# Third-layer edge scores of a graph network: query picked by one fp32 product, relation by two bf16 products, four items at a time

**Profiler page.** How to read it: one execution, slowest core, us unless ns; L and a number is a source line. 1 busy time by engine, 2 the same in 40 slices (tenths; PEclk the granted TensorE clock), 3 DMA queues, 4 the chain that set the end, 5 groups by cost and what they waited for, 6 DMA issues and landing times. The chain is left out here.

```text
span 3555.6 us, 40052 instructions
## 1 busy us (share of the span) xinstructions
PE 1935.8 (54%) x9531; PEld 1199.8 (34%) x9532; DVE 1624.2 (46%) x2691; ACT 395.2 (11%) x712; POOL 1827.2 (51%) x1786
## 2 busy tenths in 40 slices
PE   4536636553469033654365856666566455455466
PEld 2336524331346033432243322222222243243233
DVE  3159964331333055522243745566566632233248
ACT  0148810000002000000000310000000000000002
POOL 0420018777660700877687045555555577787730
PEclk8768868775679555875586865555555576586565
DMA  1434412333222464233222244344433223333311
GB/s 48 126 102 116 108 33 83 91 90 97 72 78 71 124 166 126 82 92 95 78 84 84 79 118 121 112 111 121 119 109 119 75 81 93 88 89 91 92 53 60
DMA packets 171873, 336.04 MB, mean 95 GB/s; under 512 B 38146, under 2 KB 78395, under 8 KB 171835
## 3 DMA queue, kind: packets, MB, share of 16 engines
q0 software_dynamic: 79872, 218.21, 21.2%
q1 hardware_dynamic: 91963, 117.42, 12.2%
HBM read 318.75 MB, written 16.73 MB: 94 GB/s over the span
## 5 line engine op out<-in xcount | busy, mean ns | idle before, releaser
L800 PE MATMUL ps<-arena 128*128 128x265 f32 (+2 forms) x2496 | 903.7, 520 | 784.6 <-issue 401.7
L800 PEld LDWEIGHTS ps<-arena 128*128 128x128 f32 x2496 | 593.9, 256 | 1094.1 <-issue 984.7
L627 POOL DMA_INDIRECT rows<-tab_feat,index_slot x448 | 501.0, 1118 | 620.7 <-DVE arena L1400 486.9
L627 POOL DMA_INDIRECT rows<-tab_v,index_slot x416 | 464.6, 1117 | 184.8 <-issue 132.6
L627 POOL DMA_INDIRECT rows<-tab_k,index_slot x416 | 402.6, 968 | 285.4 <-issue 208.9
L1399 DVE COPY arena<-scores 128x32 f32 (+4 forms) x156 | 30.9, 198 | 1111.0 <-DMA rows<-tab_v,index_slot 255.6
L627 POOL DMA_INDIRECT query_parts<-tab_feat,index_slot x384 | 428.5, 1116 | 144.8 <-issue 126.0
L753 PE MATMUL ps<-query_parts,arena 128*128 x1248 | 351.8, 409 | 146.4 <-issue 142.0
L729 PE MATMUL ps<-el_parts,arena 128*128 128x200 bf16 (+1 forms) x2496 | 225.2, 232 | 295.7 <-issue 127.4
L1314 DVE TENSOR_TENSOR arena<-rows,ps 128x256 f32<-128x256 f32 x416 | 168.8, 415 | 299.0 <-remote 268.1
L729 PEld LDWEIGHTS ps<-el_parts,arena 128*128 128x128 bf16 x2496 | 159.0, 108 | 312.9 <-issue 170.1
(11 more groups left out here) (200 smaller groups left out, 1809.5 us busy)
## 6 DMA issues: line engine op xcount, KB each, us to landing
arena<-rows_block_dst SPq DMA_DIRECT2D x156, 256.0 KB
arena<-rows_src_low SPq DMA_DIRECT2D x104, 256.0 KB
arena<-rows_type SPq DMA_DIRECT2D x52, 256.0 KB
rows<-tab_feat,index_slot POOLq DMA_INDIRECT x448
rows<-tab_k,index_slot POOLq DMA_INDIRECT x416
rows<-tab_v,index_slot POOLq DMA_INDIRECT x416
arena<-in_x_t SPq DMA_DIRECT2D x50, 128.0 KB, 2.2
tab_feat<-arena SPq DMA_DIRECT2D x50, 128.0 KB, 1.7
```

The source lines that it names most:

```text
L627: nc.gpsimd.indirect_dma_start(row_slots[s][:, g, :], None, table, bass.IndirectOffsetOnAxis(ap=index_slot[:, s, g:g + 1], axis=0),).then_ ...
L800: nc.tensor.matmul(ps[:, bass.ds(bs[g] & (SUM_BANKS - 1), 1), 0:width].rearrange("p a d -> p (a d)"), onehot[:, s % 2, g, :], weighted[:, ...
```

**Timings so far.**

| what | value |
|---|---|
| median of three runs | 3554.44 us |
| profiled execution, its own time / its span | 3557.31 / 3555.6 us |
| busy: PE, DVE, ACT, POOL | 54%, 46%, 11%, 51% |
| granted TensorE clock over the span | 0.655 of full speed |
| `score3`: first query product to last multiply | 2081.7 to 2808.5 us |
| clock granted in each 100 us from 2100 to 2800 | 0.50 |
| PE busy / DVE busy in 2200 to 2300 | 67.2 / 64.6 us |
| DVE one-hots of a group / reduction of a group in `score3` | 0.75 / 2.28 us |
| `node3`, the stage before (2000 to 2100): PE / DVE busy | 82.0 / 66.3 us |

**Reference program.**

```python
Q = (enh @ Wq + bq).reshape(N, H, D)      # H = 4, D = 64
K = (enh @ Wk + bk).reshape(N, H, D)
rel = rel_w[edge_relations]
mod_k = K[src] + 0.2 * rel[:, None, :]
scores = jnp.einsum('ehd,ehd->eh', Q[dst], mod_k) / D ** 0.5
```

**Change tried.** The query is kept as one fp32 table and picked by one fp32 product with an fp32 one-hot. The relation's first and second bf16 parts are stacked on 128 partitions, with the type's one-hot repeated on the upper 64, so that one product gives the sum of both parts; a second product adds the third part. ScalarE makes the one-hots. TensorE and VectorE hand over four items at a time, and VectorE's operations cover four items. In `node3` the query is written by one operation instead of split into three parts by four.

```diff
-        rel_parts = sb("rel_parts", [R, 3, R], BF16)
-        query_parts = sb("query_parts", [P, 3, BLOCKS, D], BF16)
+        query_space = sb("query_space", [P, SLOTS * GROUP * D])
+        query = query_space[:, 0:BLOCKS * D].rearrange("p (b d) -> p b d", b=BLOCKS)
+        rel_mid = sb("rel_mid", [R, R], BF16)
+        rel_stack = sb("rel_stack", [P, 2, R], BF16)
+        minus_type_no = sb("minus_type_no", [P, 1])
...
+                    sp.dma_start(rel_stack[R:P, 0, :], rel_mid[:]).then_inc(rel_in, 16)
...
# TensorE, per group
-                        for g in range(GROUP):
-                            pe.wait_ge(pair_read, u * STEP + (s * GROUP + g + 1))
-                            e = slice(g * P, (g + 1) * P)
-                            for k in range(3):
-                                part = query_parts[:, k, bass.ds(bs[g], 1), :].rearrange("p a d -> p (a d)")
-                                nc.tensor.matmul(ps[:, g, 0:D], onehot_t[:, s % 2, 1, e], part,
-                                                 start=k == 0, stop=k == 2)
-                            for k in range(3):
-                                last = nc.tensor.matmul(ps[:, g, D:D + R], onehot_t[0:R, s % 2, 0, e],
-                                                        rel_parts[:, k, :], start=k == 0, stop=k == 2)
+                        for half in range(2):
+                            pe.wait_ge(pair_read, u * (2 * SLOTS) + (2 * s + half + 1))
+                            for i in range(GROUP // 2):
+                                g = half * (GROUP // 2) + i
+                                bank, at = 2 * half + i // 2, i % 2 * D
+                                e = slice(g * P, (g + 1) * P)
+                                nc.tensor.matmul(ps[:, bank, at:at + D], query_onehot[:, s % 2, e],
+                                                 query[:, bass.ds(bs[g], 1), :].rearrange("p a d -> p (a d)"),
+                                                 start=True, stop=True)
+                                relation = ps[:, 4 + half, i * R:(i + 1) * R]
+                                nc.tensor.matmul(relation, type_onehot[:, s % 2, e], rel_stack[:, 0, :],
+                                                 start=True, stop=False)
+                                last = nc.tensor.matmul(relation, type_onehot[0:R, s % 2, e], rel_stack[0:R, 1, :],
+                                                        start=False, stop=True)
                             last.then_inc(pair_mm, 1)
...
# ScalarE, per group
+                nc.scalar.activation(type_onehot[:, z], bcast[:, z, 0], ACT.Square,
+                                     bias=minus_type_no[:]).then_inc(act_step, 1)
+                did(nc.scalar.activation(query_onehot[:, z], bcast[:, z, 1], ACT.Square, bias=minus_part_no[:]))
+                nc.scalar.activation(type_onehot[:, z], type_onehot[:, z], ACT.Relu, scale=-1.0, bias=ones[:, 0:1])
+                nc.scalar.activation(query_onehot[:, z], query_onehot[:, z], ACT.Relu, scale=-1.0,
+                                     bias=ones[:, 0:1]).then_inc(onehot_made[z], 1)
...
# VectorE, per group
+                    for half in range(2):
+                        items = slice(half * (GROUP // 2), (half + 1) * (GROUP // 2))
+                        dve.wait_ge(pair_mm, u * (2 * SLOTS) + (2 * s + half + 1))
+                        then(vec.tensor_tensor(
+                            pair_product[:, z, items, :].rearrange("p i (h d) -> p i h d", h=H3),
+                            rows[:, s, items, :].rearrange("p i (h d) -> p i h d", h=H3),
+                            ps[:, 4 + half, 0:GROUP // 2 * R].rearrange("p (i d) -> p i d", d=R).unsqueeze(2).broadcast_to(
+                                [P, GROUP // 2, H3, R]), ALU.add))
+                        all_but(0)
+                        if half:
+                            signal(slot_used[s])
+                        vec.tensor_tensor(pair_product[:, z, items, :], pair_product[:, z, items, :],
+                                          ps[:, 2 * half:2 * half + 2, :].rearrange("p q (i d) -> p (q i) d", i=2),
+                                          ALU.mult).then_inc(pair_read, 1)
+                        if half == 0 and reduce_before:
+                            reduce_scores(*reduce_before)
...
# node3, the query's copy
-                if k == 0:
-                    return vec.tensor_scalar(parts[0], got, factor, None, ALU.mult)
-                if k == 1:
-                    return vec.scalar_tensor_tensor(rest, got, factor, parts[0], ALU.mult, ALU.subtract)
...
-                    return vec.tensor_scalar(parts[1], rest, 1.0, None, ALU.mult)
-                return vec.tensor_tensor(parts[2], rest, parts[1], ALU.subtract)
+                return vec.tensor_scalar(block_of(query, t, j)[:, 0], got, factor, None, ALU.mult)
```

More of the change, by code:

```diff
@@ L142, in graph_layers @@
             "p (k d) -> p k d", k=3)
-        more_rows = query_parts[:].rearrange("p k b d -> p (k b d)").bitcast(F32)[:, 0:SLOTS * GROUP * D].rearrange(
-            "p (s g d) -> p s g d", s=SLOTS, g=GROUP)
+        more_rows = query_space[:].rearrange("p (s g d) -> p s g d", s=SLOTS, g=GROUP)
         row_slots = [rows[:, s] for s in range(SLOTS)] + [more_rows[:, s] for s in range(SLOTS)]
@@ L206, in graph_layers @@
         product = v[3].rearrange("p (s g d) -> p s g d", s=2, g=GROUP)
+        v = views(2 * GROUP * P, 2 * GROUP * P, GROUP * P, 2 * GROUP * D)
+        query_onehot = v[1].rearrange("p (s e) -> p s e", s=2)
+        type_onehot = v[2].bitcast(BF16).rearrange("p (s e) -> p s e", s=2)
+        pair_product = v[3].rearrange("p (s g d) -> p s g d", s=2, g=GROUP)
         v = views(2 * GROUP * P, 2 * GROUP * AW)
@@ L263, in graph_layers @@
         parts_made = sem("attention_term_parts_made")
+        rel_in = sem("relation_part_moved")
         stats_made = sem("row_statistics_made")
@@ L462, in score_rows @@
                 begin(sp, name, ["dve", "pe", "act"])
+                if layer == 2:
+                    sp.wait_ge(parts_made, layer + 1)
+                    sp.dma_start(rel_stack[R:P, 0, :], rel_mid[:]).then_inc(rel_in, 16)
                 flat = [rows_d[x].rearrange("i e -> (i e)") for x in (first, "block_dst")]
@@ L579, in _ @@
             did(nc.gpsimd.tensor_scalar(minus_part_no[:], part_no[:], -1.0, None, ALU.mult))
+            did(nc.gpsimd.tensor_scalar(minus_type_no[:], part_no[:], float(R), float(R), ALU.is_ge, ALU.mult))
+            did(nc.gpsimd.tensor_tensor(minus_type_no[:], minus_type_no[:], part_no[:], ALU.subtract))
             pool.sem_inc(consts, 1)
@@ L742, in pair_scores @@
                 begin(pe, name, ["dve", "act", "sp"])
+                pe.wait_ge(rel_in, 16)
                 with nc.tensor.Fori(0, TURNS) as u:
@@ L746, in pair_scores @@
                         pe.wait_ge(onehot_made[s % 2], nth(u, s) + (layer * HALF + 2))
-                        for g in range(GROUP):
-                            pe.wait_ge(pair_read, u * STEP + (s * GROUP + g + 1))
-                            e = slice(g * P, (g + 1) * P)
-                            for k in range(3):
-                                part = query_parts[:, k, bass.ds(bs[g], 1), :].rearrange("p a d -> p (a d)")
-                                nc.tensor.matmul(ps[:, g, 0:D], onehot_t[:, s % 2, 1, e], part,
-                                                 start=k == 0, stop=k == 2)
-                            for k in range(3):
-                                last = nc.tensor.matmul(ps[:, g, D:D + R], onehot_t[0:R, s % 2, 0, e],
-                                                        rel_parts[:, k, :], start=k == 0, stop=k == 2)
+                        for half in range(2):
[12 more added lines that the diff above has]
+                                                        start=False, stop=True)
                             last.then_inc(pair_mm, 1)
-                pe.wait_ge(pair_mm, ITEMS)
+                pe.wait_ge(pair_mm, 2 * GROUPS)
                 end()
@@ L982, in _, with onehots @@
             begin(act, "score1", ["dve", "pe"])
-            def onehots(u, s, first=False):
+            def onehots(to, layer, u, s, freed=None):
                 z = s % 2
[L986 to L991, removed]
+                act.wait_ge(bcast_in[z], nth(u, s) * 32 + 32 * (layer * HALF + 1))
+                if freed:
+                    act.wait_ge(*freed)
+                did(nc.scalar.activation(to[:, z], bcast[:, z], ACT.Square, bias=minus_part_no[:]))
+                nc.scalar.activation(to[:, z], to[:, z], ACT.Relu, scale=-1.0,
                                      bias=ones[:, 0:1]).then_inc(onehot_made[z], 1)
             for s in range(SLOTS):
-                onehots(0, s, first=s < 2)
+                onehots(onehot_t, 0, 0, s, (score_mm[s % 2], 1) if s >= 2 else None)
             with nc.scalar.Fori(0, TURNS - 1) as u:
@@ L998, in _ @@
                 for s in range(SLOTS):
```

(87 more changed lines are left out.)

**Estimate beforehand.** TensorE, with its late instruction stream, was taken to bound the third layer's scores. Late issue 85 us less, `node3` 0 to 8 us less and about 4 us of added cost summed to about -86 us: 3468 us, range 3400 to 3550.

**Effect.** New time over old: 1.0031, so close to no change.

The changed kernel took 3563.46 us (median of 42 runs, 3535.56 to 3583.75), the kernel before 3553.39 us (42 runs). The ratio is 1.0031, 95% interval 1.0018 to 1.0044: slower by 0.3%, some 10 us, where 86 us less had been forecast.

A forecast was written before the change was run, and what follows sets the result against it.

The forecast's parts named there:

- if the late-issue time follows the count: Third layer's scores: TensorE's "issue" idle, 0.60 us an item, falls with its instruction count by 0.2 us an item, 85 us.
- GpSimd is not the limit: Third layer's scores: 293 gathers keep GpSimd busy 283.8 of 500 us, and part of its idle time awaits a free slot.
- The gapless pace: TensorE's item-after-item pace in the third layer's scores stays near 1.05 us: fp32 query 0.85, relation an estimated 0.2.
- only leaves it room: VectorE in the third layer's scores sheds the one-hots and merges its calls; no time was counted for this.
- `node3` was forecast at 0 to 8 us: `node3` loses vector work, but TensorE bounds it, so the gain is 0 to 8 us.
- way to the other side: Third layer's scores: fixed-length spells stay, fp32 costs 0.15 us an item more, fours make engines wait: +50 us, 3605 us.

**Why the prediction was wrong.**

**The main cause.** The stage is paced by the loop of GpSimd's gathers and not by the products. Two groups' gathers are issued in one burst of about 20 us; products that TensorE makes late in a burst reach VectorE only about its end; only then is a slot given back and the next burst begun, some 7 us later. This cycle takes 27.15 us before and 27.57 us after: the change left the burst at 20 us and the end of the wait about the burst's end. That gathers set it is shown by leaving them out: the changed kernel's stage fell from 744.4 to 583.6 us, the old kernel's from 734.4 to 435.3 us. That the hand-back of the slot sets it is shown by moving one VectorE operation of 2.28 us behind it: with no work removed the kernel took 3455.52 us against 3498.63 us of the kernel before on the same chip, ratio 0.9876; the change as made had 1.0031, on the first chip.

**The step that failed: "if the late-issue time follows the count" of TensorE instructions.** The prediction took the gaps marked "issue" for TensorE's own instruction stream running late, and let them shrink with the number of instructions, 85 us. In the old kernel without gathers the same products, as many, ran without a gap. The late issue did shrink after the change, from 178 to 15.5 us in 500 us, and nothing was gained: the wait moved to VectorE, whose idle time in the same stretch rose from 196.7 to 234.8 us.

**"GpSimd is not the limit" was wrong too.** The prediction argued that its gathers were busy only 283.8 of 500 us, and read its waits for a slot as slack. With the 0.30 us between two gathers a burst fills 20 us of each cycle of 27, and the waits are a link of the loop: the slot waits for VectorE, VectorE for products that reach it late while GpSimd gathers. An engine busy for 57% can be the pace when its idle time is the answer to its own bursts.

**The gapless pace, forecast at 1.05 us an item, was mis-sized.** It measured 1.37 us: the query 1.02 us instead of 0.85, the relation 0.35 instead of 0.2. The 0.85 was scaled from fp32 items at a mixed clock; at the granted clock of 0.50, the lower of the two levels, which held through the stage before and after, an fp32 product takes 1.02 us from its start to the next (2310.94 to 2311.96), four times the 0.25 us of one bf16 product of as many columns (three took 0.75 us, 2317.77 to 2318.52, in the kernel before). The Trainium skill, FP8 and Floating Point Precision, section TensorE Precision Notes, has true fp32 take four passes through the array; the trace agrees, with 1.02 us against 0.25. The longer product did not decide the outcome: with the query picked by one bf16 product, TensorE's busy time fell by 343 us and the stage by 21 us.

**VectorE's merged calls were put at nothing, "only leaves it room", without a look at their order.** The change set the head sums of the group before ahead of the hand-back, where the old kernel has them behind it. With them put back behind it the stage took 692.1 us instead of 744.4 us, and the kernel was 43 us faster than the kernel before, half of the forecast gain. So the order cost about 52 us and turned a gain into a loss. Where the 43 us come from, merged calls or fewer TensorE instructions, no run separates. `node3` was forecast at 0 to 8 us and gave nothing (93.6 and 93.3 us of products).

**Why slower by 0.3% and not even.** The stage is 10 us longer. In one cycle of each trace the old kernel's next burst began 4.74 us after VectorE's wait ended (2336.14 to 2340.88), the changed one's 6.67 us after it (2305.59 to 2312.26); over the 19 cycles of each trace the means are 6.3 and 7.2 us. A cycle 0.42 us longer, 26 times, is 11 us. That the order of the head sums is worth more than that is shown by the run that moved them, 52 us of the stage; which savings made up for the rest is not shown. The prediction's way to the other side had fixed spells that stay and engines that wait for each other when they hand over by fours. The wait stayed, but of the 50 us of cost 10 came.

**What to carry to other kernels.**

Before pricing a wait that the profile gives to nobody ("issue", "remote"), lay the timelines of all engines over one cycle and ask with whose work it begins and ends; here it ended with GpSimd's bursts, on whichever engine it was shown. When a loop of buffers joins two engines, its period is the burst plus the way from release to hand-back, and an instruction standing ahead of the hand-back costs about its whole length in every period (2.28 us here, 52 us over the stage), while a large saving elsewhere gives little: 343 us less of TensorE's work gave 21 us. A run with the suspected transfer left out gives the floor of the compute side at once: 435.3 us before, 583.6 us after.

**What the runs showed of the hardware.**

While GpSimd issues a burst of indirect gathers, products that TensorE finishes in the burst's second half can reach other engines late. After the change both halves of a group stood recorded as ended, at 2295.32 and 2300.79, in a burst from 2282.89 to 2302.67; the semaphore on which VectorE awaits the first half and ScalarE both was raised at 2305.57 and 2305.73, and they went on at 2305.59 and 2305.75. In the runs without gathers each of 104 raises of the changed kernel, and each of 416 of the old one, is recorded 0.014 us behind the recorded end. Before the change TensorE's own instructions came 0.7 us apart or more in the same phase; without gathers they did not. With three quarters fewer bytes most of it was left (707.8 us of stage, against 744.4 us with all and 583.6 us with none). What holds the products back, the issue of the gathers, their descriptors or something behind both, no run here separates. The Trainium skill, Perfetto Trace Analysis, section "Summary: the profiler window per engine type", says that TensorE's ends are estimates and that a semaphore's way is not in the window. This case's 4.8 us between the second half's recorded end and VectorE's start lie in that unseen part, so the trace does not tell which of the two was late.
